# Turned maxima copied once and spread by VectorE, contexts turned back in mid-step, part copies ahead of the sums' copy

## What was changed

ScalarE copies the 12 turned rows once into pkT (rows 96 to 107, bf16), and VectorE spreads them from there four times into `stack`. The sums wait for ScalarE's copy and no more for VectorE's. The contexts are turned back after the first half of the scores, and the part copy is issued ahead of the copy of the sums to ot_sb.

```diff
-        def peak_rows(it, hp):
-            row = it % SLOTS1 * JH + hp * JH // 2
-            return stack[PEAK_ROWS, row:row + JH // 2, :]
+        def peak_rows(it):
+            row = it % SLOTS1 * JH
+            return stack[PEAK_ROWS, row:row + JH, :]
...
                 it = 2 * h + p
                 act.wait_ge(peaks_T[L], it + 1)
-                if since(h, p, LAG):
-                    act.wait_ge(st_done[L], JH * (it - LAG + 1))
-                if L:
-                    nc.scalar.activation(peak_rows(it, 0), ps_peaks.unsqueeze(1).to_broadcast([PEAKS, JH // 2, SEQ]), ACT.Copy).then_inc(pkT_saved[1], 1)
-                else:
-                    nc.scalar.activation(pkT[0:PEAKS, p, :], ps_pkT, ACT.Copy).then_inc(pkT_saved[0], 1)
+                if since(h, p, LAG) and L:
+                    act.wait_ge(peaks_stacked, it - LAG + 1)
+                elif since(h, p, LAG):
+                    act.wait_ge(st_done[0], JH * (it - LAG + 1))
+                rows, src = (PEAK_ROWS, ps_peaks) if L else (slice(0, PEAKS), ps_pkT)
+                nc.scalar.activation(pkT[rows, p, :], src, ACT.Copy).then_inc(pkT_saved[L], 1)
...
                         exps(1, *s, (2, 3))
+                    if it in PARTS1_AT:
+                        part(1, *PARTS1_AT[it])
                     if live(v[0]):
                         save_ot(1, 2 * v[0] + v[1])
 
                 for it in range(ITERS + LAG):
                     step(it // 2, it % 2)
-                    if it in PARTS1_AT:
-                        part(1, *PARTS1_AT[it])
...
                 if j == 0:
-                    pe.wait_ge(pkT_saved[L], 2 * h + p + 1)
-                if L and j == 2:
-                    pe.wait_ge(peaks_stacked, 2 * h + p + 1)
+                    pe.wait_ge(peaks_stacked if L else pkT_saved[0], 2 * h + p + 1)
...
-                if L and since(h, p, 1):
-                    pe.wait_ge(peaks_stacked, it)
...
+                        if hp == 0 and live(t[0]):
+                            turn_back(1, 2 * t[0] + t[1])
                         if hp == 0 and live(k[0]):
                             turn_peaks(1, *k)
                     if live(v[0]):
                         if live(k[0]):
                             pe.wait_ge(pkT_saved[1], 2 * k[0] + k[1] + 1)
-                            pe.wait_ge(peaks_stacked, 2 * k[0] + k[1] + 1)
                         sum_values(1, *v)
-                    if live(t[0]):
-                        turn_back(1, 2 * t[0] + t[1])
...
                 def stack_peaks(it):
-                    dve.wait_ge(peaks_T[1], it + 1)
                     dve.wait_ge(pkT_saved[1], it + 1)
-                    nc.vector.tensor_copy(peak_rows(it, 1), ps_peaks.unsqueeze(1).to_broadcast([PEAKS, JH // 2, SEQ])).then_inc(peaks_stacked, 1)
+                    nc.vector.tensor_copy(peak_rows(it), pkT[PEAK_ROWS, it % 2].unsqueeze(1).to_broadcast([PEAKS, JH, SEQ])).then_inc(peaks_stacked, 1)
```

More of the change, by code:

```diff
@@ L752, in step @@
                 def step(h, p):
-                    s, k, v = back(h, p, LAG), back(h, p, 1), back(h, p, LAG + 1)
+                    it, s, k, v = 2 * h + p, back(h, p, LAG), back(h, p, 1), back(h, p, LAG + 1)
                     if live(s[0]):
@@ L1146, in attention1 @@
                 pe.wait_ge(pkT_saved[1], ITERS)
-                pe.wait_ge(peaks_stacked, ITERS)
                 for it in range(ITERS + 1, ITERS + LAG):
```

## The program it belongs to

```python
def _L1_attn_ref(x, Wq, bq, Wk, bk, Wv, bv, Wo, bo):
    B, S, E = x.shape
    H, D = (16, 8)
    q = (x @ Wq.T + bq).reshape(B, S, H, D).transpose(0, 2, 1, 3)
    k = (x @ Wk.T + bk).reshape(B, S, H, D).transpose(0, 2, 1, 3)
    v = (x @ Wv.T + bv).reshape(B, S, H, D).transpose(0, 2, 1, 3)
    q = _apply_rope(q, S)
    k = _apply_rope(k, S)
    attn = jnp.einsum('bhqd,bhkd->bhqk', q, k) / SCALE
    attn = jax.nn.softmax(attn, axis=-1)
    out = jnp.einsum('bhqk,bhkd->bhqd', attn, v)
    out = out.transpose(0, 2, 1, 3).reshape(B, S, E)
    return out @ Wo.T + bo
x = x + _L1_attn_ref(_layernorm(x, axis=-1), ...)
```

## Baseline

| | before |
|---|---|
| time, median of 3 runs (range) | 918.23 us (916.54 to 921.39) |
| the profiled execution | 920.91 us, span 919.1 us |
| busy over the span | PE 72%, DVE 79%, ACT 63%, POOL 47% |
| second attention, scores' matmuls (L1020) | 700.0 to 854.1 us |
| starts of the sums (L1072) on the chain that ended last | 744.00, 748.41, 752.82, 757.75, 762.67, 767.60 us |
| first load issued for each batch from the second on | 710.36, 729.62, 748.74, 768.68, 788.54, 807.93, 826.82 us |
| granted TensorE clock in 748 to 840 us / 840 to 844 us | 1.00 / 0.57 |

### Its profile

One profiled execution on the slowest core, in us unless ns is written; L12 is line 12 of the kernel. 1 busy time (PEld: TensorE's weight loads), 2 busy tenths in 40 slices (PEclk: granted clock), 3 DMA queues, 4 the chain that ended last, 5 costly groups with the idle time before them and its releaser, 6 DMA issues.

```text
span 919.1 us, 16528 instructions
## 1 busy us (share of the span) xinstructions
PE 660.5 (72%) x4761; PEld 390.3 (42%) x4808; DVE 726.9 (79%) x2431; ACT 583.0 (63%) x1693; POOL 431.8 (47%) x739
## 2 busy tenths in 40 slices
PE   6567777778687777777777877289174877778777
PEld 3233434344344344343434433189142444444445
DVE  6599999999999999999999994226376677777552
ACT  5577878888688787787877773022042677676521
POOL 3255647464474673645665457331657333332130
PEclk9799998999899998899998988589686899999989
DMA  2234010010010100100020011064112222221001
GB/s 80 74 105 120 25 37 21 16 42 15 18 40 14 44 26 26 32 14 27 15 59 24 24 47 52 17 168 120 45 29 70 81 87 85 79 85 53 2 12 34
DMA packets 44644, 45.11 MB, mean 49 GB/s; under 512 B 4580, under 2 KB 34276, under 8 KB 44556
## 3 DMA queue, kind: packets, MB, share of 16 engines
q1 hardware_dynamic: 42252, 37.77, 13.2%
q0 software_dynamic: 2304, 6.29, 2.4%
HBM read 33.04 MB, written 11.01 MB: 48 GB/s over the span
## 4 chain that ended last, share of the span: by engine, by line
DVE 41%; PE 22%; issue 11%; ACT 11%; POOL 8%; DMA 6%; SPq 1%; DVEq 0%; ACTq 0%; POOLq 0%
DVE rest L1315 8%; DVE top L1310 7%; DVE top L1296 6%; DVE top L1303 6%; ACT sign L701 6%; DVE top L1321 5%; PE ps L1072 3%; DMA ring<-parts_d 2%; PE ps L1194 2%; PE ps L1038 2%; PE ps L1203 2%; DMA parts_d<-hT 2%; PE ps L999 2%; PE ps L947 2%; POOL xn_all L601 2%
## 5 line engine op out<-in xcount | busy, mean ns | idle before, releaser
L467 POOL TENSOR_SCALAR drop<-s_sb,thr 128x256 bf16<-128x256 f32 x256 | 230.6, 920 | 164.7 <-DVE thr L1370 164.6
L701 ACT ACTIVATE sign<-s_sb,top 128x256 bf16<-128x256 f32 x512 | 253.2, 496 | 43.2 <-DVE top L1296 41.2
L999 PE MATMUL ps<-sign,far_b 128*128 128x512 bf16 x209 | 86.0, 412 | 87.4 <-DVE top L1321 68.5
L1000 PE MATMUL ps<-ones_b,low_b 128*128 128x512 bf16 x256 | 103.1, 403 | 17.2 <-ACT sign L701 15.1
L1296 DVE MAX8 top<-s_sb 128x8 f32<-128x256 f32 x256 | 95.0, 412 | 16.8 <-ACT s_sb L711 16.5
L1315 DVE MATCH_REPLACE8 rest<-top,ps 128x256 f32<-128x256 f32 x256 | 104.4, 413 | 0.0
L1004 PE MATMUL ps<-ring 128*128 128x256 bf16 x512 | 102.8, 284 | 0.0
L1038 PE MATMUL ps<-ring 128*128 128x256 bf16 x512 | 97.0, 287 | 6.0 <-ACT e_sb L679 3.5
L1321 DVE MAX8 top<-rest 128x8 f32<-128x256 f32 x256 | 98.0, 414 | 0.0
L1310 DVE MAX8 top<-ps 128x8 f32<-128x256 f32 x256 | 96.0, 416 | 2.2 <-PE ps L1004 2.2
L1303 DVE MAX8 top<-ps 128x8 f32<-128x256 f32 x256 | 94.9, 412 | 2.1 <-PE ps L1004 2.1
(11 more groups left out here) (163 smaller groups left out, 1254.3 us busy)
## 6 DMA issues: line engine op xcount, KB each, us to landing
parts_d<-hT SPq DMA_DIRECT2D x96, 64.0 KB, 2.6
ring<-parts_d SPq DMA_DIRECT2D x102, 48.0 KB
ring<-parts_d SPq DMA_DIRECT2D x34, 144.0 KB
ring<-parts_d SPq DMA_DIRECT2D x45, 96.0 KB
ring<-parts_d SPq DMA_DIRECT2D x15, 288.0 KB
ring<-in_w SPq DMA_DIRECT2D x16, 256.0 KB, 2.9
ring<-in_w POOLq DMA_DIRECT2D x16, 256.0 KB, 3.8
dispatched<-zero_rows SPq DMA_DIRECT2D x1, 1280.0 KB, 7.3
```

The costliest lines, as they stand in the source:

```text
L467: ins = nc.gpsimd.tensor_scalar(drop[:, j, qt, :], s_sb[:, p, u, :], thr[:, p, u:u + 1], None, ALU.is_lt)
L701: ins = nc.scalar.activation(sign[:, r, j % 2, qt, :], s_sb[:, p, u, :], ACT.Sign, scale=-1.0, bias=top[:, p, u, 8 * r + 7:8 * r + 8], acc ...
L999: nc.tensor.matmul(out, far_b[:], sign[:, r, j % 2].rearrange("p q n -> p (q n)"), start=True, stop=False, skip_group_check=True)
L1000: nc.tensor.matmul(out.rearrange("p (a n) -> p a n", n=P), low_b[:], ones_b[:].unsqueeze(1).to_broadcast([P, JH, P]), start=False, stop=Fa ...
```

## Measured

New time over old: 0.9951, so close to no change.

| | before | after |
|---|---|---|
| median of 20 runs each (range) | 920.19 us (916.08 to 925.75) | 915.88 us (911.87 to 924.61) |
| ratio, with its 95% interval | | 0.9951 (0.9933 to 0.997) |
| span of the profiled execution | 919.1 us | 916.4 us |

The change makes the kernel 0.5% faster, 4.3 us by the medians. The prediction was 911.5 us against a median of 918.23 us, which is 6.7 us faster; over 20 runs the median of before is 920.19 us. By the ratio the kernel got 0.49% faster (interval 0.3% to 0.7%), just inside "within 0.5%", to which I had given 0.27, and not "faster by over 0.5%", to which I had given 0.68; the interval holds both.

What follows compares the result with a forecast made beforehand. Transfers beside the second attention's steps were taken to bound it: six intervals of about 18.9 us gain 3 us, and steps 28 to 33 behind the last load gain 4 us. Sum 7 us, so 911.5 us, range 900 to 917.

Steps and rivals of the forecast that it cites:

- within 0.5%: Whole kernel: the changed time lies within 0.5% of the time before; chance 0.27.
- faster by over 0.5%: Whole kernel: the change makes it faster by over 0.5%; chance 0.68.
- The step: Second attention: a step bounded by the loop from second maximum to maximum, about 3.75 us, with a part copy about 3.9.
- The turning back of the contexts: Second attention's step: the turning back leaves the loop's head, 0.27 us.
- The 27 us: Second attention: shorter steps would give back some 27 us over 32 steps, if transfers did not run beside them.
- The price of VectorE's spread: Second attention's step: VectorE's bf16 copy inside SBUF costs 365 ns, as the copy of as many columns from sel.
- The transfers: Second attention, steps 4 to 28: six load intervals of about 18.9 us, a gain of 3 us, not 20.
- The mechanism: Second attention's transfer queue: the last store, behind earlier loads, holds back the next loads; if stores don't queue so, 895 us.
- Behind the last load: Second attention, steps 28 to 33: about 0.7 us gained each, 4 us.
- The rival that the clock gives the gain back: Second attention: longer waits idle TensorE, its clock falls, 1 us a batch: 924 us; slower by over 0.5% had chance 0.05.

## Afterwards

### Why the prediction was right, and where its sizes were off

**Main cause.** The change shortens a step of the second attention from 4.4 or 4.9 us to 3.8 us, but the transfers that bring the next batch's queries and keys come round every 19.4 us, for four steps, and four old steps took 19.2 us in the mean of the batches in which parts are made. The eight loads of a batch alone take 18.5 us from the first issue to the last landing, and the stores for the next batch, issued behind them, land when they are through; the loads read their rows three times over and keep only 0.19 of the 16 transfer engines busy. The first loads of the batches are issued over 116.46 us before and 116.38 us after. With the loads of six batches left out, the old kernel takes 916.43 us and the changed one 890.61 us; with the copies made by the stores, so that loads alone keep 0.86 of the transfer engines busy, 916.33 and 890.39 us. So the change is worth 26 us, and the kernel kept 4 of them (0.9951, interval 0.9933 to 0.997).

**The step.** I forecast 3.75 us for a step, 3.9 with a part copy, bounded by the loop of maximum, split, turned maxima, copy and spread; it was 3.76 to 3.84 us between 765 and 777 us, where it ran freely, and 3.75 to 3.95 us with the loads left out. That loop is one of two that come out equal: from the turned maxima the other goes over TensorE's turned scores and scores to the next maximum, and in one step these ended last (769.61 against 769.54 us for the spread), in the next the spread (773.45 against 773.37). I had not counted this second path; that the sum came out so near is in part luck. The part copy costs nothing now. The turning back of the contexts, which I put at 0.27 us of the old loop, takes 0.37 to 0.38 us on its chain. The 27 us that I counted for 32 free steps were 25.8 and 25.9 us in the two pairs.

**The price of VectorE's spread.** I took 365 ns from a copy of as many columns; it is 424 ns at the median and 497 ns in the mean. The step feels it by 0.08 us where a spread takes 0.57 us, since the scores end at nearly the same time.

**The transfers.** I counted six intervals of 18.9 us, the shortest seen before, a gain of 3 us. This is the term that was mis-sized: they were 19.83, 18.97, 19.88, 19.86, 18.94 and 18.90 us, a gain of 0.08 us. I had taken the longer ones for partly the steps' doing, but with faster steps the mean stayed at 19.4 us. The mechanism, that a store issued behind loads lands only when those are through, held: in sum over the six intervals the last stores waited 26.4 us before and 35.9 us after until the next loads could go. With the copies made by the stores this wait fell from 3.8 to 8.2 us to 1.8 to 3.8 us.

**Behind the last load.** I counted six steps at 0.7 us, 4 us; it was 5.0 us from the last batch's issue to the end of the sums. Not all of it is the shorter step: in the old kernel the clock fell to 0.57 from 840 to 844 us, and the step there took 5.93 us in place of 4.41, 1.5 us more, while the changed kernel has 1.00 in the same stretch and waits 1.65 us for the halves of the last load. That the term came out near is in part luck. Together the two terms give 5 us for the stage, of which the two profiled executions show 2.7 us, since the stage's first loads went 2.6 us later in the one of after; the medians show 4.3 us.

**The rival that the clock gives the gain back.** I had feared that TensorE, idle in the longer waits, would run on at a lower clock. The granted clock did fall, to 0.53 from 820 to 824 us. With twelve idle matmuls ahead of the waits it stayed at 1.00, and the kernel took 917.15 us (ratio 0.9984, interval 0.9965 to 1.0002), no faster than the changed kernel. That fits matmuls whose slower run falls in time that the next load takes anyway.

### What to carry to other kernels

Before you count a gain for each step, look for the thing that runs beside the steps and ask how often it comes round: here seven issues of loads, 18.9 to 19.9 us apart, showed a chain that four faster steps could not undercut. The distance alone didn't tell which of the two set it, as four old steps took 19.2 us too; that the last stores waited up to 7.5 us behind the loads ahead of them pointed to the transfers. Where a faster loop leaves the period of its transfers as it was, look at the share of the transfer engines in a stretch with loads alone: a share of 0.19, with TensorE soon waiting for these loads, was here no want of bandwidth but an access pattern that used few engines. And two limits that lie side by side must be lifted together: the lighter loads alone gave 3 us, the shorter step alone 4 us, both 29.

### What the runs showed of the hardware

- Loads whose source repeats its rows three times as outermost axis moved 80 GB/s at a share of 0.19 of the engines; plain loads of 72 rows moved 165 GB/s at 0.86 alone, and 273 GB/s at 0.99 with stores between them, though the pieces were smaller.
- The same copy of 12 by 1024 bf16 elements inside SBUF on VectorE took 0.42 us as a rule and up to 0.735 us. It took 0.73 us at 748.60, while GpSimd added a bias (1.26 us from 747.78), and 0.42 us at 752.58, with GpSimd idle. That GpSimd's work lengthens it is argued from such neighbours, not tried.
